# Query and key parts stored once per row that needs them, with the first sequence laid out by TensorE

## The diff under test

The parts are stored in DRAM six times over, one copy for each of `SPLITS`, by 6 stores for each sequence, and are loaded by 4 transfers of 48 rows. Sequence 0 no longer goes through DRAM: TensorE multiplies `qt` and `kt` with 0/1 matrices (`sel_q`, `sel_k`, built by ScalarE from the identity) so that the 48 rows come out in PSUM, and ScalarE and VectorE copy them to `q8[0]` and `k8[0]`. These are 28 matmuls of 512 columns, 7 for each key head, put between the pieces of `HEAD`. The scatter of expert rows moves from the end of the body after the sequence to the start of the one after that.

```diff
+RUNS = ((0, 3), (3, 2), (5, 1))
-POOL_STEPS = {'DOWN': [('SCATTER0', 2), ('SCATTER1', 3), ('SCATTER2', 4), ('SCATTER3', 4)],
+SCATTER_AT = {(0, 2): 0, (0, 5): 1, (0, 8): 2, (1, 1): 3}
+SELECT_AT = {("SPLITB", 0): 0, ("T2", 1): 1, ("QKV0", 1): 2, ("QKV1", 1): 3}
...
-                sp.dma_start(q_d[par].rearrange("c p t -> p c t"), qt[:]).then_inc(st, 16)
-                sp.dma_start(k_d[par].rearrange("c p t -> (c p) t"), kt[:]).then_inc(st, 16)
+                for g, n in RUNS:
+                    c = SPLITS[g][1]
+                    sp.dma_start(q_d[par][:, g:g + n], qt[:, 0:n]).then_inc(st, 16)
+                    sp.dma_start(k_d[par][:, g:g + n], kt[c:3 * KC:3].unsqueeze(1).to_broadcast([KC, n, T])).then_inc(st, 16)
...
-                    q_half = q_d[par].rearrange("c (j r d) t -> r c d j t", r=2, d=HD)[r]
-                    for g, (qp, kp) in enumerate(SPLITS):
-                        at = HALF * r + HD * g
-                        sp.dma_start(q8[par][at:at + HD], q_half[qp]).then_inc(ld, 16)
-                        sp.dma_start(k8[par][at:at + HD], k_d[par][:, kp].rearrange("(h d) t -> d h t", d=HD)).then_inc(ld, 16)
+                    rows_r = slice(HALF * r, HALF * r + SHIFT_ROW)
+                    sp.dma_start(q8[par][rows_r], q_d[par].rearrange("(j r d) g t -> r (d g) j t", r=2, d=HD)[r]).then_inc(ld, 16)
+                    sp.dma_start(k8[par][rows_r], k_d[par].rearrange("(h d) g t -> (d g) h t", d=HD)).then_inc(ld, 16)
...
-            parts_to_rows(0, 0, 0)
...
+                        if (kv, u) in SCATTER_AT and b >= 2:
+                            down_scatter(b - 2, par, SCATTER_AT[kv, u])
...
+            for j in range(TILES):
+                down_scatter(B - 2, 0, j)
...
+            for g, (qp, kp) in enumerate(SPLITS):
+                for h in two:
+                    a.copy(rows_of(sel_q[rows_h, :, qp, :])[:, :, :, :, g], identb[rows_h, rows_h]...)
+                for r in two:
+                    a.copy(rows_of(sel_k[:])[:, :, r, :, g], key).then_inc(s["sel_ready"], 1)
...
+            def first_rows(kv):
+                for i in range(3):
+                    item = 3 * kv + i
+                    act.wait_ge(s["first_ps"], item + 1)
+                    if i != 1:
+                        a.copy(q8[0][:, 2 * kv + i // 2], bank[2 + item % 4][:]).then_inc(s["first_rows"], 1)
+                    elif kv > 0:
+                        for r in two:
+                            part = slice(HALF * r, HALF * r + SHIFT_ROW)
+                            a.copy(k8[0][part, kv], bank[2 + item % 4][part, :]).then_inc(s["first_rows"], 1)
...
-                if kv == 0 and u == 0:
-                    pe.wait_ge(s[f"parts_loaded{par}"], 24 * 16 * past + 24 * 16)
+                if b == 0 and u == 0:
+                    pe.wait_ge(s["first_rows"], rows_copied(3 * min(kv + kv // 2, 3) + 2))
+                    pe.wait_ge(s["first_keys"], 2)
+                elif kv == 0 and u == 0:
+                    pe.wait_ge(s[f"parts_loaded{par}"], 4 * 16 * stores(b))
...
+            def select(kv):
+                for i in range(3):
+                    item, j = 3 * kv + i, 2 * kv + i // 2
+                    o = bank[2 + item % 4][:]
+                    if i == 1:
+                        last = mm(o, sel_k[:, kv], kt[:])
+                    else:
+                        half = slice(HALF * (j // 4), HALF * (j // 4) + HALF)
+                        for c in range(3):
+                            last = mm(o, sel_q[half, j % 4, c], qt[half, c], c == 0, c == 2)
+                    last.then_inc(s["first_ps"], 1)
```

More of the change, by code:

```diff
@@ L100 @@
  'T3': [('T3', 0)]}
-POOL_STEPS = {'DOWN': [('SCATTER0', 2), ('SCATTER1', 3), ('SCATTER2', 4), ('SCATTER3', 4)],
- 'OUTP': [('NORM3', 8)],
+POOL_STEPS = {'OUTP': [('NORM3', 8)],
  'QKV0': [('ADD', 1), ('REST', 3), ('LOW', 4)],
@@ L148, with stores, rows_copied @@
 WARM_NORM, WARM_SLOT = 16, 24
+def stores(b):
+    return b // 2 + b % 2
+def rows_copied(item):
+    kv, i = divmod(item, 3)
+    if kv == 0:
+        return (1, None, 2)[i]
+    return 4 * kv - 2 + (1, 3, 4)[i]
 def pre_use(b, n):
@@ L225, in build @@
         rows_d = nc.dram_tensor("expert_rows", [NE * CAP + P, ROW], F32, kind="Internal").ap()
-        q_d = [nc.dram_tensor(f"q_parts{i}", [3, QC, T], BF16, kind="Internal").ap() for i in range(2)]
-        k_d = [nc.dram_tensor(f"k_parts{i}", [KC, 3, T], BF16, kind="Internal").ap() for i in range(2)]
+        q_d = [nc.dram_tensor(f"q_parts{i}", [QC, len(SPLITS), T], BF16, kind="Internal").ap() for i in range(2)]
+        k_d = [nc.dram_tensor(f"k_parts{i}", [KC, len(SPLITS), T], BF16, kind="Internal").ap() for i in range(2)]
         xres = sb("xres", [P, B + 1, TILES, P])
@@ L239, in build @@
         two = range(2)
+        sel_q, sel_k = sb("sel_q", [P, 4, 3, P], BF16), sb("sel_k", [3 * KC, KVH, P], BF16)
         ident, identb = sb("ident", [P, P]), sb("identb", [P, P], BF16)
@@ L360, in build @@
             zclip x2 arg2 arg3 a_arg a_arg2 xbias rstd2 centred2 xn2_ready rope_mul v_ready rope_add part_hi rest_lo part_mid part_lo
-            parts_stored0 parts_stored1 parts_loaded0 parts_loaded1
+            sel_zero sel_ready first_ps first_rows first_keys parts_stored0 parts_stored1 parts_loaded0 parts_loaded1
             max_ps max_done max_joined shift_split shift_loaded0 shift_loaded1
@@ L417, in parts_to_rows @@
                 st, ld = s[f"parts_stored{par}"], s[f"parts_loaded{par}"]
-                sp.wait_ge(ld, 24 * 16 * past)
-                sp.dma_start(q_d[par].rearrange("c p t -> p c t"), qt[:]).then_inc(st, 16)
-                sp.dma_start(k_d[par].rearrange("c p t -> (c p) t"), kt[:]).then_inc(st, 16)
+                if stores(b) > 1:
+                    sp.wait_ge(ld, 4 * 16 * (stores(b) - 1))
+                for g, n in RUNS:
+                    c = SPLITS[g][1]
+                    sp.dma_start(q_d[par][:, g:g + n], qt[:, 0:n]).then_inc(st, 16)
+                    sp.dma_start(k_d[par][:, g:g + n], kt[c:3 * KC:3].unsqueeze(1).to_broadcast([KC, n, T])).then_inc(st, 16)
                 if not isinstance(b, int) or b >= 2:
                     sp.wait_ge(s["score_ps"], KVH * UNITS * (b - 1))
-                sp.wait_ge(st, 32 * past + 32)
+                sp.wait_ge(st, 2 * len(RUNS) * 16 * stores(b))
                 for r in two:
-                    q_half = q_d[par].rearrange("c (j r d) t -> r c d j t", r=2, d=HD)[r]
-                    for g, (qp, kp) in enumerate(SPLITS):
-                        at = HALF * r + HD * g
-                        sp.dma_start(q8[par][at:at + HD], q_half[qp]).then_inc(ld, 16)
-                        sp.dma_start(k8[par][at:at + HD], k_d[par][:, kp].rearrange("(h d) t -> d h t", d=HD)).then_inc(ld, 16)
+                    rows_r = slice(HALF * r, HALF * r + SHIFT_ROW)
+                    sp.dma_start(q8[par][rows_r], q_d[par].rearrange("(j r d) g t -> r (d g) j t", r=2, d=HD)[r]).then_inc(ld, 16)
+                    sp.dma_start(k8[par][rows_r], k_d[par].rearrange("(h d) g t -> (d g) h t", d=HD)).then_inc(ld, 16)
             def shift_to_rows(b, par, kv, groups):
@@ L661, in body @@
                                 xbias(b + 2)
-                            elif step.startswith("SCATTER"):
-                                down_scatter(b - 1, 1 - par, int(step[7]))
                             else:
@@ L698, in _ @@
             a.activation(small[0:NSPLAT, 0:1], logs[:], ACT.Exp, scale=-2.0).then_inc(s["s_act"], 1)
+            act.wait_ge(s["sel_zero"], 2)
+            act.wait_ge(s["ident_ready"], 11)
+            rows_of = lambda t: t.rearrange("p v (r x) -> p v r x", r=2)[:, :, :, 0:SHIFT_ROW].rearrange("p v r (d s) -> p v r d s", d=HD)
+            for g, (qp, kp) in enumerate(SPLITS):
+                for h in two:
+                    rows_h = slice(HALF * h, HALF * h + HALF)
+                    a.copy(rows_of(sel_q[rows_h, :, qp, :])[:, :, :, :, g], identb[rows_h, rows_h].rearrange("p (v r d) -> p v r d", v=4, r=2))\
+                     .then_inc(s["sel_ready"], 1)
+                key = identb[0:3 * KC, 0:3 * KC].rearrange("p (v d c) -> p v d c", d=HD, c=3)[:, :, :, kp]
+                for r in two:
+                    a.copy(rows_of(sel_k[:])[:, :, r, :, g], key).then_inc(s["sel_ready"], 1)
             act.wait_ge(s["s_pe1"], 11)
@@ L767, in split_a @@
                 act.wait_ge(s["pre_full"], n + 1)
-                if not isinstance(b, int) or b > 0:
-                    act.wait_ge(s[f"parts_stored{1 - par}"], 32 * (past + par))
+                if b > 1:
+                    act.wait_ge(s[f"parts_stored{1 - par}"], 2 * len(RUNS) * 16 * stores(b - 1))
                 a.copy(qt[:, 0:2], PREB[:].bitcast(BF16).rearrange("p (c t) -> p c t", c=2)).then_inc(s["pre_free"], 1)
@@ L812, in exp @@
                 a.activation(w_ring[u][:], SCB[score_bank(par, kv, u)][:], ACT.Exp).then_inc(s["exp_done"], 1)
+            def first_rows(kv):
```

(31 more changed lines are left out.)

## What the kernel has to compute

```python
q = _rope((x @ Wqa @ Wqb).reshape(b, s, 16, 8))
kv = (x @ Wkva @ Wkvb).reshape(b, s, 4, 8, 2)
k, v = _rope(kv[..., 0]), kv[..., 1]
scores = jnp.einsum('bqhd,bkhd->bhqk', q, jnp.repeat(k, 4, axis=2)) * 8 ** -0.5
w = softmax(where(causal, -inf, scores))
out = jnp.einsum('bhqk,bkhd->bqhd', w, v)
```

## The kernel as it stood

| | |
|---|---|
| median of 3 runs | 728.72 us (727.87 to 731.51) |
| the profiled execution | 727.74 us |
| its span | 725.9 us |
| busy: PE, DVE, ACT, POOL | 79%, 62%, 46%, 33% |
| granted TensorE clock, 75 to 175 us | about 0.50 |
| granted TensorE clock, 200 to 600 us | 0.91 to 0.97 |
| PE busy, 200 to 500 us | 258.94 us of 300 |
| parts of one sequence: stores, loads | 480 KB in 2 transfers, 1,152 KB in 24 |

### Profiler output for the unedited kernel

One profiled execution on the slowest core, in us unless ns is written; L12 is line 12 of the kernel. 1 busy time (PEld: TensorE's weight loads), 2 busy tenths in 40 slices (PEclk: granted clock), 3 DMA queues, 4 the chain that ended last, 5 costly groups with the idle time before them and its releaser, 6 DMA issues. The chain is left out here.

```text
span 725.9 us, 14464 instructions
## 1 busy us (share of the span) xinstructions
PE 575.3 (79%) x4928; PEld 328.6 (45%) x4928; DVE 449.3 (62%) x1306; ACT 334.3 (46%) x721; POOL 241.1 (33%) x299
## 2 busy tenths in 40 slices
PE   1889733079878979979978978978978977799994
PEld 1456522044444544544444444445444434366662
DVE  6287732076878867858858858768776424155552
ACT  1234813015675664665655555555555521144441
POOL 6554125020234134134143243142251022055553
PEclk9999555555999998999989989998998988799997
DMA  6700001402105014014014015004100405333330
GB/s 176 252 8 2 0 0 38 55 0 64 33 29 67 3 63 62 3 58 68 1 57 68 2 51 71 5 32 78 19 31 1 118 29 116 88 86 107 97 100 15
DMA packets 38184, 39.13 MB, mean 54 GB/s; under 512 B 6572, under 2 KB 33225, under 8 KB 38114
## 3 DMA queue, kind: packets, MB, share of 16 engines
q1 hardware_dynamic: 34066, 30.98, 19.8%
q0 software_dynamic: 3040, 6.32, 2.7%
q10 hardware_dynamic: 1008, 0.92, 0.6%
HBM read 25.45 MB, written 13.46 MB: 54 GB/s over the span
## 5 line engine op out<-in xcount | busy, mean ns | idle before, releaser
L812 ACT ACTIVATE stage<-bank 128x512 f32<-128x512 f32 x320 | 183.5, 596 | 124.4 <-PE bank L1388 121.7
L1388 PE MATMUL bank<-k,q 48*128 48x128 bf16 (+3 forms) x512 | 132.4, 328 | 49.3 <-DMA k<-k_parts 20.7
L1110 DVE TENSOR_REDUCE rowmax<-bank 128x1 f32<-128x512 f32 x128 | 84.7, 683 | 71.7 <-PE bank L1388 54.5
L1388 PE MATMUL bank<-q,k 50*128 50x384 bf16 (+3 forms) x512 | 127.9, 319 | 0.6 <-ACT stage L812 0.6
L1115 DVE TENSOR_REDUCE blocks<-bank 128x4 f32<-128x512 f32 x128 | 85.4, 684 | 35.8 <-PE bank L1388 34.2
L1388 PEld LDWEIGHTS bank<-k,q 48*128 48x128 bf16 x512 | 35.6, 96 | 131.2 <-DVE blocks L1115 43.2
L1705 PE MATMUL bank<-stage,vv 128*32 128x512 f32 (+3 forms) x1024 | 92.4, 458 | 0.0
L1388 PE MATMUL bank<-causal,identb 64*128 64x256 bf16 (+1 forms) x320 | 77.9, 245 | 0.0
L1388 PE MATMUL bank<-causal,pick 64*128 64x128 bf16 (+1 forms) x320 | 77.8, 245 | 0.0
L1388 PE MATMUL bank<-causal_t,pick 64*128 64x128 bf16 (+1 forms) x320 | 75.4, 238 | 0.0
L1388 PE MATMUL bank<-causal_t,identb 64*128 64x256 bf16 (+2 forms) x320 | 75.4, 238 | 0.0
(11 more groups left out here) (250 smaller groups left out, 1188.4 us busy)
## 6 DMA issues: line engine op xcount, KB each, us to landing
q<-q_parts SPq DMA_DIRECT2D x96, 64.0 KB
stage<-expert_rows SPq DMA_DIRECT2D x47, 128.5 KB
gate_up<-in_gate_up SPq DMA_DIRECT2D x1, 4096.0 KB, 14.0
q_parts<-qt SPq DMA_DIRECT2D x8, 384.0 KB, 2.7
k<-k_parts SPq DMA_DIRECT2D x96, 32.0 KB
xres<-in_x SPq DMA_DIRECT2D x8, 256.0 KB, 4.3
expert_rows<-pad_rows SPq DMA_DIRECT2D x10, 128.5 KB
q<-shift_t SPq DMA_DIRECT2D x64, 4.0 KB
```

Of the source, the lines that this page charges most:

```text
L812: a.activation(w_ring[u][:], SCB[score_bank(par, kv, u)][:], ACT.Exp).then_inc(s["exp_done"], 1)
L1110: v.tensor_reduce(most[:, r, j, qtile:qtile + 1], filled[:], AX, ALU.max).then_inc(s["max_done"], 1)
L1388: mm = lambda o, l, r, start=True, stop=True: t.matmul(o, l, r, start=start, stop=stop)
```

## Expected

The prediction took one 20.74 us PE wait for sequence 0's key load as the bound. Gains of 9.5 us at the start and 5 us from the clock, with 0 in the loop, summed to -14.5 us: 714 us, range 705 to 724.

## On the chip

The edit saved 4.1% of the run time.

| | before | after |
|---|---|---|
| median, 10 runs each | 729.68 us (722.78 to 737.54) | 699.35 us (693.92 to 707.88) |
| ratio, with its 95% interval | | 0.9594 (0.9552 to 0.9636) |
| the profiled execution; its span | 727.74 us; 725.9 us | 700.76 us; 699.0 us |
| busy: PE, DVE, ACT, POOL | 79%, 62%, 46%, 33% | 82%, 65%, 50%, 34% |
| busy time of PE | 575.3 us | 575.6 us |

The medians are over all runs, the ratio over those in the faster of the two states that both kernels show. The change made the kernel 4.1% faster, 26.9 us of span between the two profiled executions. TensorE is busy for the same time in both, although it has 28 more matmuls to do. So some waiting went away, and some of its other matmuls became shorter.

A forecast was written before the change was run, and what follows sets the result against it.

The forecast's parts named there:

- The step that failed: In the loop bodies, doubled stored bytes, far fewer transfers and moved scatters should change nothing: 0 us.
- PE is the limit in the loop: In the loop bodies, PE sets the pace and loads are issued a body ahead, so transfers and scatters count 0 us.
- Wait removed, selecting matmuls added: At the loop's start, a 20.7 us key-load wait goes and 28 matmuls costing 11.2 us come: 9.5 us gained.
- Clock: Around the first score units, dense PE work raises the clock earlier, shortening about 17 us at half clock by 5 us.
- New stores and loads: In the loop bodies, twice the stored bytes and far fewer transfers should change nothing: 0 us.
- a rival in which the row-maximum shifts queue behind the doubled stores and the scatters: Seven bodies lose 3 us each on one DMA queue, 21 lost against 14.5 gained: 735 us; slower by over 0.5%: 0.04.
- The sum: Over the whole kernel, the start and clock gains with nothing from the loop bodies: -14.5 us, giving 714 us.
- the third term: In the loop bodies, changed stores and loads and moved scatters were counted as 0 us.

## Afterwards

### Why the prediction was wrong, and what the time went to

The main cause of the measured outcome is one that the prediction counted as nothing: the four indirect DMAs, called scatters here, that GpSimd issued 1.3 us apart, 128 expert rows each. They held up ScalarE, VectorE and TensorE together by 2.2 to 3.2 us in each of the last five of the eight loop bodies, and after such a wait TensorE ran at the lower of its two clock levels. The change splits them into one and three with 5.1 to 5.6 us between, in all bodies but the last. Over four bodies in the middle of the loop, with the same matmuls in them, this took TensorE's busy time from 192.80 to 181.34 us and its idle time from 29.10 to 25.51 us, at a granted clock of 0.99 in place of 0.93: 15.05 us in all, most of it clock.

With the scatters moved alone the kernel took 716.13 us against 730.28, 14.2 us less; with the scatters put back alone the changed kernel went from 699.35 to 716.96 us, 17.6 us more (13.7 us by the ratios to the kernel before, since these two were not timed side by side). With the four in a row at their new place in the program the kernel took 714.28 us, and with a 1.8 us memset between them 697.66 us, so it is the spacing and not the place or the age of the rows. In the traces of all eight kernels those four bodies took 218 to 222 us with four scatters in a row and 205 to 209 us without.

Point by point:

- The step that failed is the sentence that twice the stored bytes, far fewer transfers and the moved scatters "should change nothing" in the loop bodies, "I count 0 us". The last six loop bodies and what follows gave 16.4 of the 26.9 us between the two profiled executions, 15.05 of them in the four bodies named above. The sign of it could be read before the change: the trace of the kernel before has ScalarE and VectorE both waiting on "remote" for 12.2 and 16.9 us between 200 and 565 us, each time beside four scatters. "PE is the limit in the loop" was argued from its busy share of 86%. That left the other 14% without a name, and did not ask how much of the busy time was spent at the lower clock.
- Wait removed, selecting matmuls added. The prediction took 20.7 us off, put 28 matmuls at 0.40 us in, and had 9.5 us left. Measured, the first transpose of the negated row maxima, which comes after all 28 matmuls and ten row maxima, moved from 156.36 to 145.24 us, 11.1 us earlier, of which 0.4 had been gained before the matmuls began. That term held, and came out 1.2 us too small: a full-width matmul took 0.43 us to the next and not 0.40, and some 2 us of the 28 lay beside waits that were there anyway, net of the hand-offs, where it had put 0.
- Clock. The prediction added 5 us, since dense matmuls from 121 us on should raise the granted clock 20 us sooner, before the first score units. It did rise 18 us sooner, at 160 us against 178 us, but after the first score unit (153.90 us) and not before it, though TensorE had been busy 21.02 of 22 us at 0.50. It then fell back to the lower level from 174 to 177 us and from 195 to 198 us, where the kernel before held the upper one. Between that transpose and the start of the second body the lead grew only from 11.1 to 11.7 us (210.71 against 199.02 us at the first transposes of that body), so this term was 0.6 us and not 5.
- New stores and loads. Counted as zero too, with a rival in which the row-maximum shifts queue behind the doubled stores and the scatters. That rival did not occur: no body shows a new wait for a transfer, and the scatters go through another queue, since GpSimd issues them and SyncE the shifts. But the new transfers are not worth zero. With the 24 old loads put back in the changed kernel TensorE waits 5.7 us in body 0, and that body takes 6.2 us longer. The matmuls are not needed for such a wait: with the scatters moved alone it is 3.2 us there.
- The sum. Matmuls with new stores and loads, scatters as before, took 716.96 us against 730.28, 13.3 us less by the medians and 10 to 22 by the interval. That this is near the forecast of 14.5 us is partly luck: by the two traces the terms it is made of gave 11.1 and 0.6 us, where 9.5 and 5 had been put. What put the time outside the forecast range is the third term, 14 to 18 us.

What holds the engines up is not shown. The waits end during a run of four scatters or just after it, and vanish when it is thinned out; the profile gives them no owner. In body 3 of the kernel before they end at 320.83 and 320.90 us, while the data of the fourth scatter moves (320.7 to 321.1 us). It was not tried whether the number of rows, their writes to DRAM, or the writing of their descriptors does it.

### What to carry to other kernels

A wait that two or three engines share at the same moment and that the profile gives to no engine is a lead: look at what GpSimd and its DMA queue do there. Issue indirect DMAs with other GpSimd work or idle time between them; here three in a row did no visible harm and four cost about 3 us of waiting in a body, and more by the clock. With the four in a row as the starting point, 1.8 us of work inserted three times on an engine that is not the limit made the kernel faster. A short wait of TensorE can cost more than its length: compare the busy time of the same matmuls and the granted clock on both sides, not the idle time alone. And a transfer that just lands in time is a cost that waits for the next change: the 24 loads held nothing up in body 0 of the kernel before, and cost 3.2 us with the scatters moved alone and 5.7 us with the selecting matmuls.

### What the runs showed of the hardware

A run of four scatters delays engines that share no data with it. Fetching of instructions does not explain it: in the kernel before VectorE and ScalarE waited between 426 and 431 us, and the DMA queues list no instruction packet from 422 to 434 us (queue and kind: packets, MB, share of 16 engines):

```profile
q0 software_dynamic: 192, 0.53, 12.3%
q1 hardware_dynamic: 69, 0.02, 0.6%
```

The wait also costs clock. The windows of the kernel before around the wait of body 3 (columns as in the windows above):

```profile
318.00:320.00 2.00, 0.22 (x6) 0.07 (x2) 0.00 (x0) 0.03 (x1) 1.70 (x2) 1.00 0.37 134
320.00:322.00 2.00, 0.86 (x10) 0.71 (x12) 0.69 (x1) 0.74 (x2) 0.12 (x1) 0.84 0.18 66
322.00:324.00 2.00, 2.00 (x19) 0.70 (x20) 0.69 (x1) 1.76 (x4) 0.09 (x1) 0.50 0.02 4
```

TensorE was busy 0.22 of 2 us, and from 322 us on, while busy 2.00 of 2 us, it had a clock of 0.50, the lower of its two levels. Over four bodies this is the larger part of the loss: 11.5 us of longer matmuls against 3.6 us of idle time.

The scatter's record on GpSimd is 0.97 us long, and the software queue still moves data after the last one: in body 3 the record ends at 320.12 us and the queue's last packets move until 321.1 us. By the Trainium skill, page "Perfetto Trace Analysis", section "DMA Instruction — SWDGE (GPSIMD)", the record ends when the descriptors have been generated and not when the data has moved. That agrees with what this trace shows.

Two selecting matmuls that follow each other in the kernel after, timeline:

```profile
135.18 0.63 PE L1443 MATMUL bank<-qt,sel_q 64*128 64x512 bf16 x1
...
135.61 0.63 PE L1443 MATMUL bank<-qt,sel_q 64*128 64x512 bf16 x1
```

They start 0.43 us apart at the half clock, 512 columns each. By the Trainium skill, page "TensorE: Matmul & The Clock Gate", section "Wait — 56ns, not 53.3ns?", it is 426.7 ns; the trace agrees.

The clock itself did not follow TensorE's busy share. It stayed at 0.50 (1.2 GHz) from 121 to 143 us with 21.02 us busy, and on until 160. The same page of the Trainium skill, section "What's actually happening", says that "the default state is throttled, and activity releases the throttle"; here 35.9 us of busy time in the 39 from 121 to 160 us (21.02, 11.26 and 3.60 us in the windows to 143, 156 and 160) did not release it, so a busy share in the profile is not enough to forecast the clock. Which property of the work raised it at 160 us is open.
